# Local attention: the band of the transposed scores kept by VectorE after the exponential instead of by mask matmuls before it

### Which function is being tuned?

```python
def local_attention(q, k, v):            # q, k normalised and rotated
    w = n // WINDOW                      # WINDOW = 64, n = 512, 8 heads of 64
    bq = q.reshape(b, h, w, WINDOW, d) * QK_SCALE
    bk, bv = look_around(bk), look_around(bv)     # the window before, and this one
    sim = jnp.einsum('bhwid,bhwjd->bhwij', bq, bk)
    mask = (i < j) | (i > j + WINDOW) | (j == -1)
    sim = jnp.where(mask, -jnp.finfo(sim.dtype).max, sim)
    attn = jax.nn.softmax(sim, axis=-1)
    out = jnp.einsum('bhwij,bhwjd->bhwid', attn, bv)
```

### Which lines change?

The third of the three steps of the scores goes, with its mask. After each exponential VectorE computes E = min(E, 3.0e38) * keep in place, with keep being ones inside the band and zeros outside. The product with the values waits for this step instead of the exponential. The exponential's PSUM banks are still released by the exponential.

```diff
-    c["mask_k"] = band.astype(bf)
+    two_windows = np.tile((band == 0).astype(np.float32), (1, 2))
+    c["keep_k"] = np.where(np.arange(P)[:, None] < WINDOW, two_windows[:, 0:P], two_windows[:, WINDOW:WINDOW + P])
...
-        mask_k, mask_q = sb("mask_k", [P, P], BF16), sb("mask_q", [P, 2, P], BF16)
+        keep_k, mask_q = sb("keep_k", [P, P]), sb("mask_q", [P, 2, P], BF16)
...
                 def values_of_pair(n, g):
 
                     u, c = divmod(n, CHUNKS)
-                    pe.wait_ge(S["E_sb"], 2 * (n + 1))
+                    pe.wait_ge(S["kept_sb"], 2 * (n + 1))
...
                     for j in range(TILES):
-                        for step in range(3):
+                        for step in TWO:
                             for e in TWO:
                                 for half in TWO:
...
-                                    elif step == 1:
-                                        pe.matmul(o, neg_sel[rows, c, :], m[rows, at], start=False, stop=False, skip_group_check=True)
                                     else:
-                                        last = pe.matmul(o, ident_b[rows, rows], mask_k[rows, 0:at.stop - at.start], start=False, stop=True, skip_group_check=True)
+                                        last = pe.matmul(o, neg_sel[rows, c, :], m[rows, at], start=False, stop=True, skip_group_check=True)
...
+                    if pair is not None:
+                        for e in TWO:
+                            dve.wait_ge(S["E_sb"], 2 * pair + e + 1)
+                            kept = E[pair % 2][:, e, :].rearrange("p (j t) -> p j t", t=P)
+                            dve.scalar_tensor_tensor(kept, kept, 3.0e38, bcast_mid(keep_k[:], 1, TILES), ALU.min, ALU.mult).then_inc(S["kept_sb"], 1)
                     if n is not None:
                         t0 = tab[n // TILES // BATCH]
                         for t, bank in enumerate((Q, K)):
```

More of the change, by code:

```diff
@@ L940, in local_attention_layers @@
             qk_ps v_ps sq_sb v_sb rot_sb ss_sb add_sb clamped lns_sb r0_sb newton rn_sb nrm_sb tr_ps QT_sb KT_sb
-            max_ps max_sb mS_sb mT_ps mT_sb sT_ps E_sb pv_ps rd_sb on_sb ot_ps oT_sb
+            max_ps max_sb mS_sb mT_ps mT_sb sT_ps E_sb kept_sb pv_ps rd_sb on_sb ot_ps oT_sb
             wo_ps x1_sb h2_sb hc_ps sq2_sb var_ps lnv_sb rs_sb hn_sb g_ps gl_sb a_ps u_sb w2_ps xo_sb""", "b")
@@ L947, in load_constants @@
         def load_constants(eng):
-            for dst, name in ((ident, "ident"), (ident_b, "ident_b"), (centre, "centre"), (mask_k, "mask_k"), (mask_q, "mask_q"),
+            for dst, name in ((ident, "ident"), (ident_b, "ident_b"), (centre, "centre"), (keep_k, "keep_k"), (mask_q, "mask_q"),
                               (neg_sel, "neg_sel"), (cols, "cols"), (mean_w, "mean_w")):
```

### Where does the old version spend its time?

The page is one execution under the profiler, slowest core; times in us unless marked ns, Lnnn a source line. Parts: engine busy times, 40 slices in busy tenths (PEclk is TensorE's granted clock), DMA queues, the critical chain, the costliest instruction groups (busy, mean ns, idle before and its releaser), DMA issues. The chain is left out here.

```text
span 1391.9 us, 37894 instructions
## 1 busy us (share of the span) xinstructions
PE 1179.3 (85%) x15917; PEld 625.9 (45%) x15917; DVE 921.1 (66%) x1480; ACT 677.7 (49%) x1054; POOL 589.6 (42%) x659
## 2 busy tenths in 40 slices
PE   4356999999989888167899999999999999999851
PEld 2122333333333333034666655666556665666411
DVE  7778797978966662057676667766677666674226
ACT  3323656666565545123455455554555555554320
POOL 4565356374562300336445554355543555432000
PEclk9776999999999999679999999999999999999965
DMA  1432336243352420421101121011110122101023
GB/s 51 102 90 52 78 71 133 51 102 88 68 124 52 91 41 10 142 51 43 44 10 44 52 52 39 22 44 52 51 48 14 44 52 51 43 3 52 18 70 121
DMA packets 64371, 82.23 MB, mean 59 GB/s; under 512 B 9890, under 2 KB 48076, under 8 KB 63180
## 3 DMA queue, kind: packets, MB, share of 16 engines
q1 hardware_dynamic: 57712, 76.45, 22.5%
q10 hardware_dynamic: 6492, 3.38, 0.8%
HBM read 42.61 MB, written 22.02 MB: 46 GB/s over the span
## 5 line engine op out<-in xcount | busy, mean ns | idle before, releaser
L1527 POOL TENSOR_TENSOR b_W<-b_W,b_rot 128x512 f32<-128x512 f32 x128 | 160.3, 1273 | 286.8 <-DVE b_rot L1454 286.8
L578 DVE TENSOR_REDUCE a_mN<-a_ps 128x2 f32<-128x256 f32 (+3 forms) x256 | 202.3, 817 | 61.1 <-PE a_ps L378 60.7
L698 ACT ACTIVATE a_E<-a_ps 128x768 f32<-128x768 f32 (+1 forms) x192 | 168.8, 879 | 136.8 <-PE a_ps L404 134.1
L418 PE MATMUL a_ps<-a_E,a_v 128*36 128x512 f32 (+3 forms) x1024 | 176.7, 445 | 18.7 <-DVE a_Ot L598 10.3
L1173 PE MATMUL b_ps<-b_w_qkv,b_hT 128*128 128x512 f32 x384 | 185.8, 619 | 6.1 <-DMA b_hT<-xs 4.6
L1453 DVE TENSOR_TENSOR b_W<-b_ps,b_tab 128x512 f32<-128x512 f32 x128 | 87.8, 686 | 124.3 <-ACT b_sq L1330 124.3
L1322 ACT ACTIVATE b_E<-b_ps 128x512 f32<-128x512 f32 x128 | 69.4, 595 | 155.1 <-PE b_ps L1141 155.1
L1490 POOL TENSOR_TENSOR b_W<-b_W,b_rn 128x512 f32<-128x512 f32 x128 | 129.9, 1042 | 2.4
L372 PE MATMUL a_ps<-a_k,a_q 48*64 48x128 bf16 (+3 forms) x1024 | 78.5, 307 | 37.4 <-DVE a_mN L578 18.8
L1173 PEld LDWEIGHTS b_ps<-b_w_qkv,b_hT 128*128 128x128 f32 x384 | 68.5, 192 | 79.4 <-issue 63.3
L418 PEld LDWEIGHTS a_ps<-a_E,a_v 128*36 128x36 f32 x1024 | 46.0, 112 | 109.1 <-issue 62.8
(11 more groups left out here) (188 smaller groups left out, 2611.9 us busy)
## 6 DMA issues: line engine op xcount, KB each, us to landing
a_Pq<-kept_probs SPq DMA_DIRECT2D x128, 72.0 KB
b_v_even<-b_v SPq DMA_DIRECT2D x16, 520.0 KB, 5.3
b_v_even<-b_v SPq DMA_DIRECT2D x16, 390.0 KB, 6.2
split_rows<-a_s SPq DMA_DIRECT2D x16, 384.0 KB, 2.7
a_q<-split_rows SPq DMA_DIRECT2D x32, 192.0 KB, 4.5
a_k<-split_rows SPq DMA_DIRECT2D x32, 192.0 KB, 5.8
split_rows<-a_s SPq DMA_DIRECT2D x16, 256.0 KB, 2.1
b_xT<-xs SPq DMA_DIRECT2D x16, 256.0 KB, 2.7
```

The costliest lines, as they stand in the source:

```text
L418: last = pe.matmul(ps[64 * e:64 * e + NODES * AUG, PV, P * j:SEQ], v2[:, j, at:at + NODES * AUG], E[g % 2][:, e, E_OFF[j]:E_OFF[j] + E_COL ...
L578: dve.tensor_reduce(mN[G_ % 2][:, i, 2 * pp:2 * pp + 2], ps[:, first:first + 2, off:off + P * i + P], AX_X, ALU.max).then_inc(S["max_sb"], 1)
L698: act.activation(E[g % 2][:, :, CHUNK_OFF[c]:CHUNK_OFF[c] + n], ps[:, S0:S0 + 2, 0:n], ACT.Exp, scale=SCALE_A).then_inc(S["E_sb"], 1)
L1527: pool.tensor_tensor(w, w, r, ALU.add).then_inc(S["add_sb"], 1)
```

### What were the times without the change?

| | |
|---|---|
| time, median of 3 (lowest to highest) | 1393.14 us (1391.42 to 1393.2) |
| the profiled execution: its own time / span of the profile | 1393.53 / 1391.9 us |
| mean granted TensorE clock | 0.941 |
| busy: TensorE, weight load, VectorE, ScalarE, GpSimd | 1179.3, 625.9, 921.1, 677.7, 589.6 us |
| TensorE / VectorE busy, 700 to 1200 us | 99.3 / 69.1% |
| L1141, the mask matmuls to be removed, 700 to 1200 us | 752, 54.6 us of overlapped busy time |
| L1322, exponential, 128x512 | 128 of 595 ns |
| L1453, rotation: idle time of VectorE ahead of it | 124.3 us, ended by ScalarE's squares |
| GpSimd L1490 / L1527, 128x512 | 128 of 1042 ns / 128 of 1273 ns |

### What was predicted before the run?

TensorE was taken to set the pace, 98 to 99% busy between 700 and 1300 us. A loss of +1.0 to +1.6 us per unit over 14 units gave +14 to +22, taken as +17: 1410 us, range 1386 to 1424.

### Did it help?

The edit cost 2.0% of the run time.

| | before | with the change |
|---|---|---|
| time, median of 4 (lowest to highest) | 1392.28 us (1389.7 to 1393.2) | 1420.54 us (1417.85 to 1421.38) |
| span of the profiled execution | 1391.9 us | 1418.7 us |
| ratio, with its 95% interval | | 1.0203 [1.0183, 1.0223] |
| busy: TensorE, VectorE, GpSimd | 1179.3, 921.1, 589.6 us | 1168.1, 1035.5, 603.7 us |
| TensorE busy, 700 to 1200 us | 99.3% | 93.7% |

The change makes the kernel 28 us slower. TensorE has less work and now waits.

A forecast was written before the change was run, and what follows sets the result against it.

The forecast's parts named there:

- The bounds of its own sum, 14 to 22 us: Per unit -0.22 in slot 2, 0 in slot 3, +0.6 to +0.9 in slots 0 and 1 each; over 14 units, +14 to +22 us.
- The removal, 0.22 us per slot: On TensorE, 16 small mask matmuls per slot go, each group of four about 0.055 us; over 64 slots 14 us.
- A first product of 1.3 to 1.6 us beside GpSimd, and a second at 0.69: VectorE, slots 0 and 1: GpSimd normalises just while the first product runs, stretching it to 1.3 to 1.6 us from 0.69.
- The sum put the rotations 0.6 to 0.9 us later: In slots 0 and 1 the slowed first product sends VectorE's rotations 0.6 to 0.9 us later, and TensorE waits for them.
- Nothing kept in slots 0, 1 and 3 even without the collision: Two 0.69 us products end 0.2 us late, giving back the gain in slots 0 and 1; slot 3's VectorE queue equally tight.
- The rival for the other side: Normalisation's repeated-column operand may leave VectorE alone: products 0.69 us, about 0.3 us per unit kept, 1388 us; faster by over 0.2% 0.24.
- The count of 14 units: The loss of +1.0 to +1.6 us per unit falls on the 14 units that have rotations beside pairs.

### Why was the prediction right in direction and short in size?

The prediction was 1410 us in a range of 1386 to 1424; the change measured 1420.54 against 1392.28 us. It said slower, and for the cause that the runs bear out; the loss came out at 28 us where 17 were forecast. The bounds of its own sum, 14 to 22 us, miss that; only the wider range that was put around the time holds it.

**The main cause.** The new products read two SBUF tensors on VectorE just while GpSimd normalises in slots 0 and 1 of each unit. There each pair takes 2.64 and 2.70 us instead of 1.29, the rotations behind them start 3.32 to 3.38 us after the projection's start instead of 1.86, and TensorE, which needs the rotated banks, stands: slots 0 and 1 grow by 1.23 and 1.24 us. With GpSimd's normalisation cut to an eighth of its columns and the products where the change has them, the kernel took 1380.7 us, about 40 less, while the same cut in the kernel before gave 1389.75 us, only 1.6 less than the uncut kernel before took beside it (1391.35). With the products behind the rotations in just these two slots it took 1384.9 us.

**The removal, 0.22 us per slot: right.** In the kernel before, a group of four mask matmuls starts at 907.09 and the next group of scores at 907.14; this gave about 0.055 us for each of the four mask groups of a slot. With the masks taken off and nothing put in their place, the kernel took 1378.2 us, 13.1 us less than the kernel before beside it; the forecast of the term was 14. The 54.6 us of busy time that the page gave to the mask line between 700 and 1200 us say nothing of this, since groups on different quarters of the array overlap.

**A first product of 1.3 to 1.6 us beside GpSimd, and a second at 0.69: the step that failed, in size.** The collision was read from one pair of rows in the first attention, 1.63 us against 0.69. In slot 0 the first product took 1.19 us, less than the forecast, and the second 1.53, more than twice its price. The sum had the collision for the first product alone, as if GpSimd were done by then; indeed its 4.04 us of normalisations from 906.40 in the kernel before end near 910.4. But the waits are mutual: GpSimd's last normalisation is itself held back by the first product (1.49 instead of 1.04 us) and so stands in the way of the second. Both products, not one, have to be priced at the shared rate. The pair of rows that was read held the better rule: GpSimd's product ended at 100.85 (99.26 + 1.59) and VectorE's at 101.39 (99.76 + 1.63), 0.54 us behind it, and in the changed kernel each product again ended 0.55 us behind GpSimd's. What has to be known is when GpSimd ends, not the longest duration seen. The sum put the rotations 0.6 to 0.9 us later; they came 1.46 us later in slot 0 and 1.52 in slot 1, counted from the projection's start. Less the 0.22 us of the removal that is 1.24 to 1.30 us, and the slots grew by 1.23 and 1.24. This is TensorE waiting for the rotations, as the prediction had it.

The Trainium skill has this in SBUF — State Buffer, Who interferes with whom: a VectorE instruction with two SBUF inputs contends with a GpSimd instruction that reads SBUF, because its second input comes through the interface that the two engines share. The trace agrees with it in both directions: the products stretched from 0.69 to 1.53 us at most, and the GpSimd line from a longest 1053 ns before to 1492 ns after. The same section says that an instruction with at most one SBUF input, outside the two-port modes (faster modes of VectorE that use both of its ports), does not contend. The trace agrees: VectorE's product of PSUM with the reciprocals at 918.00 took 0.69 us with GpSimd normalising all along, and the rotations (PSUM and a table in SBUF) took 681 ns after the change against 686 before. Which interface the two engines wait for is the page's statement; the runs here show only the times.

**Nothing kept in slots 0, 1 and 3 even without the collision: wrong, and small.** It was held that two products of 0.69 us would give back the whole 0.22 us of the removal. With the small normalisation slot 0 took 11.05 us against 11.17 before, slot 1 9.27 against 9.38. Products of 0.69 us start 0.60 us apart, and the rotations came 0.10 us later in slot 0 (1.96 us after the projection's start instead of 1.86), not the whole 0.22. In slot 3 the changed kernel was 0.17 us shorter (11.19 against 11.36), where 0 was forecast.

**The rival for the other side: its condition was false.** The way in which the change could still have gained held that GpSimd's normalisation, whose second operand is a repeated column, leaves VectorE alone; the products of 1.19 and 1.53 us beside it show that it doesn't. What the rival would have brought is shown nearly by the small normalisation: 1380.7 us, of which 1.6 us are the cut itself, so about 1382, where 1388 was named.

**The count of 14 units: near, in part by luck.** 14 units x 2.06 us, the growth of a unit in the middle of the stage, is 28.8 us, and 28.3 were measured. But the first two of the fourteen grew by only 0.7 and 1.6 us, and what follows the last projection got 0.7 us shorter; the two profiled executions differ by 26.8 us.

### What carries over to other kernels?

Before work moves from a busy TensorE to an idle VectorE, look at what GpSimd does in just that idle gap: products of two SBUF tensors on VectorE, met by products on GpSimd, took 2.7 us instead of 1.3, and the rotations behind them made TensorE wait for nearly all of it. Price every such product in the stretch as if the two engines took turns, GpSimd's included, since its delay keeps the collision alive. The same two products placed behind the rotations, in the slots where GpSimd normalises, turned a kernel that was 2.0% slower than before the change into one 0.4% faster (ratio 0.9957 [0.9944, 0.9971]).

### What did the runs show of the hardware?

- VectorE and GpSimd took turns. Beside a GpSimd product that had begun 0.4 us earlier (1.04 us alone), a VectorE product of two SBUF tensors ended 0.55 us after it; the next GpSimd product ended 0.90 us after that one, the next VectorE product 0.55 us after that.
- GpSimd's normalisation holds VectorE up although its second operand is one value repeated 64 times: the longest product beside it took 1529 ns, against a median of 693. In the first attention of the kernel before, a product of the same shape beside a GpSimd product of two full tensors took 1.63 us. Its first operand is a full SBUF tensor in both cases; no run here has a repeated operand alone.
- A VectorE product of PSUM and one SBUF tensor took 0.69 us in the midst of GpSimd's normalisations, as it does alone.
- A queue that depends on the end of TensorE's own work moves up with it. The weight load that waits for the rotations in slot 0 stood idle 0.17 us both before and after the mask matmuls ahead of it (0.22 us per slot) were taken away, and the slot became shorter by the whole of them (11.17 to 10.94 us).
